# Attention beside a quantized FFN: the FFN's tiles in blocks of eight instead of in turn

## The diff under test

The first eight slots of a step now hold the eight FC1 tiles, the last eight the FC2 tiles. The SiLU of a block, which writes a `Y` that FC2 of the block two back still reads, is put 9.5 slots behind the last FC1 tile instead of 6.5; the short time of 2.5 now goes to the first two blocks of a column group instead of the last two. The other times follow from `tile_of`.

```diff
@@ tile_of
     step, j = divmod(r - 16, 16)
-    if j % 2 == 0:
-        return 1, ci, step + 2, j // 2
-    return 2, ci, step, j // 2
+    if j < 8:
+        return 1, ci, step + 2, j
+    return 2, ci, step, j - 8
@@ timetable
         if kind == 1:
             (act if g == 0 else dve).append((n + 1, "f1", n))
             if g == 7:
-                t = n + (2.5 if k >= NF - 2 else 6.5)
+                t = n + (2.5 if k < 2 else 9.5)
                 act.append((t, "silu", K))
                 pool.append((t + 2.7, "yl", K))
         elif g % 2 == 0:
```

## The program it belongs to

```python
# per core: x is (2048, 1024); F = 4096, quantization groups of 128 rows
xn = layernorm(x)
q, k, v = xn @ Wq + bq, xn @ Wk + bk, xn @ Wv + bv
scores = where(causal, q @ k.T / 32, -1e30)
m = max(scores)                       # one maximum for the whole sequence
w = exp(scores - m); w = w / sum(w)   # and one sum
attn = w @ v

h = layernorm(xn) * gamma + beta
w1 = (fc1_q - 128) * fc1_scales       # one scale per 128 rows and column
w2 = (fc2_q - 128) * fc2_scales
y = silu(h @ w1 + fc1_bias)
ffn = xn + 0.5 * (y @ w2 + fc2_bias)
out = x + attn + ffn
```

## The kernel as it stood

| what | before |
|---|---|
| time, median of three runs | 1757.14 us (1754.76 to 1758.41) |
| the profiled execution's own time | 1754.43 us |
| its span, slowest core | 1752.7 us |
| TensorE busy | 1692.9 us (97%) |
| VectorE, ScalarE, GpSimd busy | 74%, 52%, 59% |
| VectorE busy in 200 to 400 us, 600 to 750 us, 1500 to 1720 us | 172.16 of 200, 127.28 of 150, 155.53 of 220 us |
| TensorE busy in 200 to 400 us, 600 to 750 us, 1500 to 1720 us | 191.53 of 200, 149.81 of 150, 220.00 of 220 us |
| longest waits of TensorE | 18.1 us in the setup; 5.6 us (FC1 tiles, for the FC2 additions of VectorE); 4.0 us (FC1 tiles, for the weight load) |
| a tile at 1307.49 us: its first matmul to the start of its read | 0.70 us (read starts at 1308.19 us) |

### Profiler output for the unedited kernel

One profiled execution on the slowest core, in us unless ns is written; L12 is line 12 of the kernel. 1 busy time (PEld: TensorE's weight loads), 2 busy tenths in 40 slices (PEclk: granted clock), 3 DMA queues, 4 the chain that ended last, 5 costly groups with the idle time before them and its releaser, 6 DMA issues.

```text
span 1752.7 us, 31695 instructions; the slowest of 8 cores (1746.0 to 1752.7 us)
## 1 busy us (share of the span) xinstructions
PE 1692.9 (97%) x7996; PEld 785.1 (45%) x7996; DVE 1296.1 (74%) x1813; ACT 918.6 (52%) x1431; POOL 1036.4 (59%) x849
## 2 busy tenths in 40 slices
PE   7959989999999999999999999999999999999998
PEld 3424435444444444445444444444444444444443
DVE  5756998887776998667776776776766877776675
ACT  3445666666654555444444578787445333333333
POOL 0443667777645697445556577777666545555556
PEclk9979999999999999999999999999999999999999
DMA  9135855556435442123224534343214643523222
GB/s 299 47 96 174 229 147 166 165 169 191 146 127 164 129 145 97 49 73 105 87 73 139 163 112 134 105 132 103 76 49 137 198 124 120 160 79 97 70 76 97
DMA packets 111821, 221.13 MB, mean 126 GB/s; under 512 B 14112, under 2 KB 21280, under 8 KB 111648
## 3 DMA queue, kind: packets, MB, share of 16 engines
q1 hardware_dynamic: 111648, 219.11, 40.5%
HBM read 155.10 MB, written 63.96 MB: 125 GB/s over the span
## 4 chain that ended last, share of the span: by engine, by line
PE 86%; DVE 4%; DMA 4%; issue 2%; ACT 1%; POOL 1%; SPq 1%; DVEq 0%; POOLq 0%; ACTq 0%
PE PB L678 12%; PE PB L680 12%; PE PB L669 12%; PE PB L670 12%; PE PB L778 10%; PE PB L741 9%; PE PB L759 9%; PE PB L728 8%; PE PB L592 1%; DMA Q<-hq 1%; DMA XT<-xT 1%; DMA WS<-wqk 1%; DVE YP L1202 1%; PE PB L609 1%; DVE ACQ L1135 1%
## 5 line engine op out<-in xcount | busy, mean ns | idle before, releaser
L1422 POOL TENSOR_TENSOR ACC<-ACC,TMP 128x512 f32<-128x512 f32 x512 | 658.6, 1288 | 506.4 <-ACT TMP L900 487.2
L1202 DVE SCALAR_TENSOR_TENSOR YP<-PB,CST,YP 128x512 f32<-128x512 f32 x896 | 670.0, 748 | 204.2 <-PE PB L670 164.2
L900 ACT ACTIVATE TMP<-PB,CST 128x512 f32<-128x512 f32 x496 | 339.7, 685 | 630.4 <-PE PB L680 627.5
L1217 DVE SCALAR_TENSOR_TENSOR ACC<-PB,CST,ACC 128x512 f32<-128x512 f32 x512 | 382.5, 747 | 168.5 <-PE PB L680 149.5
L669 PE MATMUL PB<-H,Q 128*128 128x512 bf16 x1024 | 388.5, 379 | 12.2 <-DVE ACC L1217 5.6
L678 PE MATMUL PB<-Y,Q 128*128 128x512 bf16 x1024 | 388.3, 379 | 3.1 <-DVE YP L1202 1.9
L680 PE MATMUL PB<-Y,Q 128*128 128x512 bf16 x1024 | 388.3, 379 | 1.2 <-POOL Y L1408 1.2
L670 PE MATMUL PB<-H,Q 128*128 128x512 bf16 x1024 | 388.6, 379 | 0.0
L778 PE MATMUL PB<-PP,VT 128*128 128x512 bf16 (+2 forms) x960 | 263.6, 347 | 0.0
L741 PE MATMUL PB<-XC,BT 128*128 128x512 bf16 (+3 forms) x960 | 260.5, 347 | 0.2 <-DVE BT L1224 0.2
L759 PE MATMUL PB<-WV,XC 128*128 128x512 bf16 x768 | 247.3, 379 | 0.0
(11 more groups left out here) (107 smaller groups left out, 1315.3 us busy)
## 6 DMA issues: line engine op xcount, KB each, us to landing
Q<-hq SPq DMA_DIRECT2D x192, 256.0 KB, 2.9
QST<-q SPq DMA_DIRECT2D x64, 512.0 KB, 5.7
hq<-Q SPq DMA_DIRECT2D x64, 256.0 KB, 2.8
XNAT<-x SPq DMA_DIRECT2D x16, 512.0 KB, 8.9
hS<-SOUT SPq DMA_DIRECT2D x28, 256.0 KB, 2.6
SIN<-hS SPq DMA_DIRECT2D x28, 256.0 KB, 3.0
hP<-PST SPq DMA_DIRECT2D x28, 256.0 KB, 2.6
PP<-hP SPq DMA_DIRECT2D x28, 256.0 KB, 4.8
```

The source lines that it names most:

```text
L900: scalar.activation(TMP[u % 4][:], PB[ffn_bank(n)][:], AF.Identity, scale=sc).then_inc(a_f2, 1)
L1202: vector.scalar_tensor_tensor(YP[K % 2][:], PB[ffn_bank(n)][:], S1[:, k * 8 + g:k * 8 + g + 1], YP[K % 2][:], ALU.mult, ALU.add).then_inc( ...
L1217: vector.scalar_tensor_tensor(ACC[:, g, :], PB[ffn_bank(n)][:], sc, ACC[:, g, :], ALU.mult, ALU.add).then_inc(v_f2, 1)
L1422: gpsimd.tensor_tensor(ACC[:, g, :], ACC[:, g, :], TMP[u % 4][:], ALU.add).then_inc(g_acc, 1)
```

## A guess before measuring

TensorE, 97% busy, was taken to bound the kernel; losses of 18, 5 and 20 us, total 43 us, less 6 us saved, made 37 us more: 1793 us, range 1764 to 1825 us.

## Timing with the edit

New time over old: 1.0569, so slower.

The changed kernel took 1858.01 us, the kernel before 1757.29 us in the same comparison: the ratio is 1.0569, with a 95% interval of 1.0548 to 1.059. That is 100.7 us more; 37 had been forecast. One of the four executions took 2043.88 us, with one die at a granted clock of 0.85 to 0.87 instead of 0.99; it is left out of the ratio, and the experiments too are compared by executions without such a drop.

The account below looks back on a forecast made before the run.

Parts of the forecast that it names:

- the late start: At each FC1 block's beginning: ScalarE's first FC1 read comes 1.6 us after the last FC2 read, 0.86 us late.
- the dependent reads: Seven FC1 reads on VectorE: 0.91 us start to start; the block falls behind 0.15 us per tile, 0.9 us in all.
- the limit of five banks: Within an FC1 block: five banks allow about 2.3 us of lag; the lag at the eighth tile is 1.9 us.
- the exponential steps: Steps where ScalarE also loads the SiLU table, 1.28 us, ahead of the first read: about 1 us in each of 20, 20 us.
- a step of the last group without side work: Last column group: without side work nothing stalls, so no loss.
- the dense early steps: Early steps with side work in the block: 0.5 us lost in each of 37, 18 us.
- The middle: Steps in the middle of the kernel: 5 us lost.
- the last 40 steps: End of the kernel: free, no loss.
- 6 us saved at starts of column groups: TensorE's waits at starts of column groups or weight loads, 5.6 us and 4.0 us: 6 us counted as won.

## Looking back

### Why the prediction was right in kind and too small in size

**The main cause.** The kernel went from 1757 to 1858 us; 1793 us had been forecast, 1764 to 1825. In each block the reads of the FC1 tiles fall behind TensorE by more than five banks hold. Two things make the lag. The reads begin late, since both SiLUs stand between ScalarE's read of the last FC2 tile and that of the first FC1 tile (1.63 us in a plain step, 3.05 us where the table is loaded). And the seven reads on VectorE wait for one another, 0.92 us each, while a slot lasts 0.755 us. From the second column group on the two are needed together: there the change cost 53 us, and with the late start taken away 3 us of it was left; in the second and third it cost 46 us, and with the slow reads taken away 9 us was left. In all the change cost 99.3 us in the four column groups. With the SiLUs one place later 33.6 us of that was left; with the reads made independent of each other (most of them left out of the sum of y) 34.9 us, although the last group kept its slow reads; with both 15.6 us. With four banks instead of five it was 179.4 us. So 84 of the 99 us go with this lag.

**What the prediction had right.** That the kernel gets slower; the late start, the dependent reads and the limit of five banks as the mechanism; and the exponential steps as the dearest regular ones. In a step of the last group without side work it expected nothing, and nothing was lost.

**Where it failed.** The step that failed is the size of the terms in the sum, above all that of the dense early steps: 18 us were counted there and 55 us measured, 37 of the 62 us by which the sum fell short. The other terms were off too:

- *The dense early steps, 0.5 us in each of 37, 18 us.* They cost 55 us: 46.4 us in the first column group and 8.8 us in the first seven steps of the second. Side work was put at 0.4 to 0.7 us an instruction; in the first group the seven reads took 5.5 to 8.9 us from first to last on the slowest core, with three diagonal rows of 3.64 us in one block. Taking only the short side work out of the FC1 blocks gave back 8.3 us of the 46.4; with the reads begun in time and made independent 31.7 us were gone. And the sum had no term for ScalarE standing at another instruction ahead of the first FC1 read: in three steps its normalisation waited for GpSimd (0.5 to 1.8 us), and the read came 3.6 to 5.0 us behind the last FC2 read; in the first step it waited 5.5 us for a transfer.
- *The exponential steps, about 1 us in each of 20, 20 us.* They cost 29.1 us, 1.27 us each. The table load moves the first read by 1.42 us (3.05 against 1.63), not by its 1.28 us alone, and each dependent read takes 0.165 us more than the slot, not 0.15.
- *The middle, 5 us, and the last 40 steps, free.* The later steps of the second group cost 6.4 us, the last ten of the third 2.6 us, the last group 6.8 us. One instruction of side work is enough to pass the limit there: 0.3 us a step.
- *6 us saved at starts of column groups.* Nothing was saved: from the last read of a group to slot 15 of the next it takes 14.5, 13.9 and 13.7 us in both kernels. The longest of the waits counted, 5.3 us, did not lie at such a start but at 232.5 us, where VectorE computes statistics of x, and that step grew from 21.1 to 23.4 us; the waits for the weights stayed (4.0 us from 570 us on before, 7.4 us from 600 us on after). The place of a wait has to be looked up before it is counted as removed.

The terms together measure 99 us against the 37 of the prediction.

**What stays open.** 15 us in the first column group are there with both parts of the lag taken away, 13 of them in three steps. The largest, 6.2 us, is the first step; it costs 5.0 us in the changed kernel, and the trace shows a reason that no experiment touched. SyncE's list, first of the kernel before, then of the changed one, and ScalarE's normalisation in the changed one:

```profile
152.77 0.32 SPq L1540 DMA_DIRECT2D hX<-XN  x1
...
155.28 0.43 SPq L1566 DMA_DIRECT2D QST<-q  x1
```

```profile
155.52 0.33 SPq L1566 DMA_DIRECT2D QST<-q  x1
155.95 0.38 SPq L1540 DMA_DIRECT2D hX<-XN  x1
```

```profile
161.86 0.81 ACT L863 ACTIVATE HS<-HN,CST 128x512 bf16<-128x512 f32 x1 [5.47 <-DMA hX<-XN]
```

The new tile order puts a load of weights ahead of the store of the normalised x, the store goes out 3.2 us later, and ScalarE's normalisation, which stands ahead of the first FC1 read, waits for it, 4.0 to 6.0 us on the eight cores; in the kernel before it does not wait there. Whether the store's place alone makes this loss was not tested. The second of the three steps (4.6 us) holds the three diagonal rows. Moving ScalarE's normalisation behind the first FC1 read took the loss out of three of the four steps it was aimed at and put it into others (27.7 us left of 30.5). Which instruction should stand where was not settled, and the shorter time of the first two SiLUs, a part of the change, was not tested by itself.

**The Trainium skill beside it.** The Trainium skill, "VectorE: DVE Perf Modes", section "The DRAIN you can't avoid", measured eight copies on VectorE and found that a semaphore behind each costs nothing extra. The reads here agree as far as they go: every one signals a semaphore, and one that waits for none of its neighbours starts 0.66 to 0.67 us after the one before, whose record lasts 0.74 us. What costs time here is the wait for the read just before: 0.92 us start to start, and taking that wait away in three groups gave 64 us back. The Trainium skill, "ScalarE: Activation LUTs", section "What ACT_TABLE_LOAD costs", gives 1283 ns for the load, and the trace agrees (1283 ns in the mean), and about 1380 ns more of draining, which is not seen here: the load delays what follows by 1.42 us in all. The measurement decides.

### What to carry to other kernels

Alternating two kinds of tiles also spreads their readers: if one kind is read by a chain of dependent instructions slower than a tile, bunching those tiles builds up a lag within the block even when the reader has time enough on average, and only the banks hold it. Count the lag from the instruction that begins the chain, with everything that stands ahead of it in its engine's list, and leave room for one piece of side work. When the tile order changes, the order of every other engine's list changes its meaning too: here one place for two SiLUs was worth 66 of 99 us. The list of loads and stores is one of them.

### What the runs showed of the hardware

For these reads (128x512 float32 out of PSUM) a wait of a VectorE instruction for the one just before it costs 0.25 us (0.92 against 0.67 us start to start), of which the trace shows 0.17 us as idle. A regular wait of TensorE can be almost invisible: of 29 us lost in the exponential steps the view of waits showed 7.3 us and TensorE's whole idle time 13.0 us, because a matmul's record outlasts the start of the next by 0.17 us. Only the length of a step, read between two reads of the same kind, showed it in full.
